# Four dot products of the next batch placed elsewhere in the vector engine's program, and V's splits put in the order of their products

**Profiler page.** One profiled execution on the slowest core, in us unless ns is written; L12 is line 12 of the kernel. 1 busy time (PEld: TensorE's weight loads), 2 busy tenths in 40 slices (PEclk: granted clock), 3 DMA queues, 4 the chain that ended last, 5 costly groups with the idle time before them and its releaser, 6 DMA issues.

```text
span 1777.9 us, 28924 instructions
## 1 busy us (share of the span) xinstructions
PE 1760.7 (99%) x8944; PEld 1499.5 (84%) x8944; DVE 1357.0 (76%) x2742; ACT 792.7 (45%) x1410; POOL 1132.3 (64%) x1197
## 2 busy tenths in 40 slices
PE   9999999999999999999999999999999999999999
PEld 7788888888888888888888888888888888888888
DVE  7777777777777777877777777778777777877765
ACT  5544444444443444444444434443444444444432
POOL 3766666666665666666666656666666666566664
PEclk9999999999999999999999999999999999999999
DMA  7255444554455554444545545445545454454432
GB/s 244 60 131 104 105 122 120 122 127 94 116 122 122 130 100 107 119 122 121 124 90 124 122 120 132 95 110 122 121 122 120 94 123 122 120 134 95 108 82 72
DMA packets 843450, 206.22 MB, mean 116 GB/s; under 512 B 790862, under 2 KB 791118, under 8 KB 843364
## 3 DMA queue, kind: packets, MB, share of 16 engines
q1 hardware_dynamic: 843364, 204.94, 49.5%
HBM read 73.75 MB, written 33.55 MB: 60 GB/s over the span
## 4 chain that ended last, share of the span: by engine, by line
PE 83%; DVE 7%; ACT 6%; issue 4%; DVEq 0%; ACTq 0%
PE bank_gv L1103 10%; PE bank_gv L1102 10%; PE bank_gv L1101 10%; PE bank_af L1101 7%; PE bank_af L1102 7%; PE bank_af L1103 7%; PE bank_s L1102 6%; PE bank_s L1101 6%; PE bank_s L1103 6%; PE bank_s L1118 5%; PE bank_s L1120 4%; PE bank_s L1121 4%; ACT xnT_hi L499 3%; DVE row L963 3%; ACT v_hi L466 2%
## 5 line engine op out<-in xcount | busy, mean ns | idle before, releaser
L452 ACT ACTIVATE row<-x_sb,offset,rstd 128x512 f32<-128x512 f32 x128 | 104.1, 814 | 287.7 <-POOL offset L651 287.7
L1101 PE MATMUL bank_gv<-xnT_hi,m_hi 128*128 128x512 f32 x512 | 199.4, 389 | 1.6 <-DVE gT_lo L946 1.6
L1101 PE MATMUL bank_gv<-wv_hi,ctx_hi 128*128 128x512 f32 x512 | 199.6, 390 | 1.2 <-DVE v_lo L758 0.9
L1101 PE MATMUL bank_af<-v_hi,gT_hi 128*128 128x512 f32 x512 | 199.9, 390 | 0.6 <-DVE v_lo L758 0.6
L1102 PE MATMUL bank_af<-v_lo,gT_hi 128*128 128x512 f32 x512 | 199.6, 390 | 0.0
L1101 PE MATMUL bank_s<-ctx_hi,gT_hi 128*128 128x512 f32 x512 | 199.3, 389 | 0.0
L1103 PE MATMUL bank_af<-v_hi,gT_lo 128*128 128x512 f32 x512 | 199.2, 389 | 0.0
L1103 PE MATMUL bank_gv<-wv_hi,ctx_lo 128*128 128x512 f32 x512 | 199.2, 389 | 0.0
L1103 PE MATMUL bank_gv<-xnT_hi,m_lo 128*128 128x512 f32 x512 | 199.2, 389 | 0.0
L1102 PE MATMUL bank_gv<-wv_lo,ctx_hi 128*128 128x512 f32 x512 | 199.2, 389 | 0.0
L1102 PE MATMUL bank_gv<-xnT_lo,m_hi 128*128 128x512 f32 x512 | 199.2, 389 | 0.0
(11 more groups left out here) (171 smaller groups left out, 4811.8 us busy)
## 6 DMA issues: line engine op xcount, KB each, us to landing
x_sb<-in_x SPq DMA_DIRECT2D x128, 256.0 KB, 3.3
ctx_raw<-in_ctxT SPq DMA_DIRECT2D x32, 1024.0 KB, 5.6
out<-x_sb SPq DMA_DIRECT2D x127, 256.0 KB, 2.3
xnT_lo<-xn_blocks SPq DMA_DIRECT2D x496, 64.0 KB, 2.1
x1T_lo<-rows_blocks SPq DMA_DIRECT2D x496, 64.0 KB, 2.1
gT_lo<-rows_blocks SPq DMA_DIRECT2D x496, 64.0 KB, 2.1
x_sb<-in_wq SPq DMA_DIRECT2D x4, 256.0 KB, 4.4
x_sb<-in_wk SPq DMA_DIRECT2D x4, 256.0 KB, 4.7
```

The lines of the kernel that those rows point to most:

```text
L452: act.activation(row[:, j % 2, :], x_sb[:, slot, j, :], ACT.Identity, bias=offset1[:, j:j + 1], scale=rstd1[:, j:j + 1]).then_inc(xn1_set, 1)
L1101: pe.matmul(bank_[:, :], l_hi, r_hi, start=(c == 0), stop=False)
```

**Old kernel.**

- time, median of 3: 1780.49 us
- the profiled execution: 1780.0 us, span 1777.9 us
- PE busy: 1760.7 us, 99%
- DVE busy: 1357.0 us, 76%
- GpSimd busy: 1132.3 us, 64%
- ScalarE busy: 792.7 us, 45%
- granted TensorE clock: 1.0

**Reference program.**

```python
xn = layernorm(x)
q, k, v = xn @ Wq.T + bq, ctx @ Wk.T + bk, ctx @ Wv.T + bv
x = x + softmax(q @ k.T) @ v
W2 = W + up_aux @ (lora_up @ (lora_down @ down_aux))
x = x + layernorm(x) @ W2.T + b
```

**Modification.** On ScalarE the high parts of V's tiles 2 and 3 come right after the FFN operand sums S3 and S4 instead of after the next batch's normalised x. On DVE V's low parts 2 and 3 are parted: one dot (tile 3) and the reciprocals stand between them, and the takes follow each other with no dot between them. Dot 0 goes behind the statistics of x's tile 0 in G's stretch, dot 1 before G's low part 3, dot 2 between V's low part 0 and the second maximum. The products of dots 0 and 1, which nobody reads, go to `xn_blocks` (`spare`), those of 2 and 3 to `row`. In the first batch the splits of Wv, the dots and the splits of P are put in another order, and V's first product waits for Wv chunk by chunk. No arithmetic is added or removed.

```diff
@@ -510,9 +510,9 @@
                     act.activation(bq_rows, bq_rows, ACT.Identity, accum_out=bqbk[:, :]).then_inc(g_bias_set, 1)
                     act.wait_ge(t_done, 2)
                     act.activation(t_out, bank_t_out[0:STACK, :], ACT.Identity).then_inc(t_hi_set, 1)
+                hi_of_g(1)
+                if first:
                     hi_of_wv(0)
-                hi_of_g(1)
-                if first:
                     hi_of_wv(1)
                     hi_of_wv(2)
                     hi_of_wv(3)
@@ -549,17 +549,18 @@
                     hi_of_sum(S1, whole_S1, SUM_S1)
                     hi_of_sum(S2, whole_S2, SUM_S2)
                     hi_of_sum(S3, whole_S3, SUM_S3)
+                if first:
+                    first_hi_of_p(2)
+                hi_of_v(2)
+                if first:
+                    first_hi_of_p(3)
+                else:
                     hi_of_sum(S4, whole_S4, SUM_S4)
+                hi_of_v(3)
                 if not last:
                     for c in range(NT):
                         hi_of_xn(c)
-                hi_of_v(2)
-                if first:
-                    first_hi_of_p(2)
-                hi_of_v(3)
-                if first:
-                    first_hi_of_p(3)
-                else:
+                if not first:
 
                     act.wait_ge(f_done, of_ffn(b - 1, FROM_S1))
                     for c in range(NT):
@@ -774,13 +775,10 @@
                 dve.tensor_scalar(minus_mean[:, :], mean_var[:, :, 0], -1.0, None, ALU.mult
                                   ).then_inc(minus_mean_set, 1)
 
-            def dot_of_x(b, slot, j):
+            def dot_of_x(b, slot, j, products):
                 if j:
                     dve.wait_ge(dot_set, count(b, j - 1))
-                elif not (isinstance(b, int) and b == 0):
-
-                    dve.wait_ge(xn_turned, count(b - 1, NT - 1))
-                dve.tensor_tensor_reduce(row[:, 2 + j % 2, :], x_sb[:, slot, j, :], u_rows[:, :], 1.0, 0.0,
+                dve.tensor_tensor_reduce(products, x_sb[:, slot, j, :], u_rows[:, :], 1.0, 0.0,
                                          ALU.mult, ALU.add, dot_u[:, j:j + 1]).then_inc(dot_set, 1)
 
             def turn(blocks, j, source, done):
@@ -903,34 +901,27 @@
                     dve.wait_ge(pT_hi_set, count(b, c))
                     lo_of(pT_lo[:, c, :], full(pT_lo[:, c, :]), pT_hi[:, c, :], pT_lo_set)
 
-                def dot_of_next(j):
-                    if not last:
-                        dot_of_x(b + 1, next_slot, j)
-
-                if first:
-                    first_lo_of_p(1)
+                if first:
+                    first_lo_of_p(2)
                 lo_of_v(b, 2)
-                if first:
-                    first_lo_of_p(2)
-                lo_of_v(b, 3)
                 if first:
                     first_lo_of_p(3)
                 for j in range(NT):
                     inverse_sum(b, j)
+                if not first:
+
+                    dve.wait_ge(x1T_lo_set, of_ffn(b - 1, LO_S1))
+                    if not last:
+                        dot_of_x(b + 1, next_slot, 3, row[:, 2, :])
+                lo_of_v(b, 3)
                 if first:
 
                     dve.wait_ge(wt_sum, 4)
                 else:
                     take(b - 1, past_slot, bank_u, 0, 0, FROM_A11)
-                    dot_of_next(0)
                     take(b - 1, past_slot, bank_a12, 0, 0, FROM_A12, TOOK_A11)
-
-                    dve.wait_ge(x1T_lo_set, of_ffn(b - 1, LO_S2))
-                    dot_of_next(1)
                     take(b - 1, past_slot, bank_u, 0, 1, FROM_S2)
-                    dot_of_next(2)
                     take(b - 1, past_slot, bank_s14, 1, 1, FROM_S1)
-                    dot_of_next(3)
                     take(b - 1, past_slot, bank_u, 1, 1, FROM_S3, TOOK_S1)
                     for c in range(NT):
 
@@ -982,10 +973,20 @@
                             dve.wait_ge(wf_done, NT)
                         turn_xn(b + 1, j)
 
+                def first_dot(of, j):
+
+                    if of == 1 and j == 0:
+                        dve.wait_ge(xn_turned, count(0, NT - 1))
+                    dot_of_x(of, of, j, row[:, 2 + j % 2, :])
+
+                def dot_of_next(j, products):
+                    if not first and not last:
+                        dot_of_x(b + 1, next_slot, j, products)
+
                 if first:
                     dve.wait_ge(u_set, 2)
-                    dot_of_x(b, slot, 0)
-                    dot_of_x(b, slot, 1)
+                    first_dot(0, 0)
+                    first_dot(0, 1)
                     dve.wait_ge(g_bias_set, NT)
                 if not first:
                     x1_and_its_stats(b - 1, past_slot, 0)
@@ -999,47 +1000,59 @@
                 if not first:
                     turn_x1(b - 1, 3)
                     stats_of_next(0)
+
+                    dve.wait_ge(xnT_in, b * MOVES)
+                    dot_of_next(0, spare[:, 0, :])
                 else:
-                    dot_of_x(b, slot, 2)
-                    dot_of_x(b, slot, 3)
+                    first_dot(0, 2)
+                lo_of_g(1)
+                if first:
+                    lo_of_t()
                     lo_of_wv(0)
-                lo_of_g(1)
-                if first:
-                    lo_of_t()
-                    lo_of_wv(1)
                 else:
                     stats_of_next(1)
                     stats_of_next(2)
                     stats_of_next(3)
                 lo_of_g(2)
                 if first:
+                    lo_of_wv(1)
                     lo_of_wv(2)
                     lo_of_wv(3)
+                    first_dot(0, 3)
                     for j in range(NT):
                         stats_of_next(j)
                 means_of_next()
+                dot_of_next(1, spare[:, 1, :])
                 lo_of_g(3)
                 if first:
                     wf_sums()
-                for j in range(NT):
-                    turn_next(j)
-                maximum(0)
+                if not first and not last:
+                    dve.wait_ge(dot_set, count(b + 1, 1))
+                turn_next(0)
+                turn_next(1)
+                if first:
+                    maximum(0)
+                turn_next(2)
+                turn_next(3)
+                if not first:
+                    maximum(0)
                 lo_of_v(b, 0)
+                if not first and not last:
+
+                    dve.wait_ge(xn_turned, count(b, NT - 1))
+                dot_of_next(2, row[:, 2, :])
                 maximum(1)
                 if not first:
                     turn_p(b, 0)
+                    if not last:
+                        dve.wait_ge(dot_set, count(b + 1, 2))
                     sum_of_x1(whole_S1, full(A21[1]), ALU.add, full(A22[1]))
-                else:
-                    dot_of_x(1, next_slot, 0)
-                    dot_of_x(1, next_slot, 1)
                 maximum(2)
                 if not first:
                     turn_p(b, 1)
                     sum_of_x1(whole_S2, whole_S1, ALU.subtract, full(A11[1]), SUM_S1)
                 else:
-                    dot_of_x(1, next_slot, 2)
-                    dot_of_x(1, next_slot, 3)
-                    first_lo_of_p(0)
+                    first_dot(1, 0)
                 maximum(3)
                 if not first:
                     turn_p(b, 2)
@@ -1048,11 +1061,17 @@
                     dve.wait_ge(p_turned, count(b - 1, 2))
                     sum_of_x1(whole_S3, full(A11[1]), ALU.subtract, full(A21[1]))
                 else:
+                    first_lo_of_p(0)
+                    first_dot(1, 1)
+                lo_of_v(b, 1)
+                if first:
+                    first_lo_of_p(1)
+                    first_dot(1, 2)
+                    first_dot(1, 3)
                     lo_of_wf(W11, 0, 0, 1)
                     lo_of_wf(W21, 1, 0, 2)
                     lo_of_wf(W22, 1, 1, 3)
-                lo_of_v(b, 1)
-                if not first:
+                else:
                     dve.wait_ge(p_turned, count(b - 1, 3))
                     sum_of_x1(whole_S4, full(A12[1]), ALU.subtract, whole_S2, SUM_S2)
 
@@ -1210,14 +1229,17 @@
                 def v(j):
                     if j == 0:
                         pe.wait_ge(ctx_lo_set, count(b, NT - 1))
-                        if first:
-                            pe.wait_ge(wv_lo_set, NT)
                     if j < 2:
                         pe.wait_ge(g_lo_set, count(b, j + 2))
                     else:
                         pe.wait_ge(v_lo_set, count(b, j - 2))
+
+                    def wv_chunk(c):
+                        pe.wait_ge(wv_lo_set, c + 1)
+
                     product(bank_gv[j % 2], lambda c: (ctx_hi[:, c, tile(j)], ctx_lo[:, c, tile(j)]),
-                            lambda c: (wv_hi[:, c, :], wv_lo[:, c, :]), v_done)
```

(22 more changed lines are left out.)

**After the run.** The edit saved 1.2% of the run time.

The kernel takes 1759.53 us after the change (median of 4 runs, 1758.53 to 1761.68) against 1780.47 us before: a ratio of 0.9884 with a 95% interval of 0.9867 to 0.9901, or 20.9 us less. The profiled execution took 1760.25 us with a span of 1758.4 us, and 1780.0 us with 1777.9 us before.

A forecast was written before the change was run, and what follows sets the result against it. The prediction took PE, busy 99% of the span, to bound the kernel, so only gaps between its matmuls could be won. Its sum was 1780.5 - 19.8 + 4.7 - 2 = 1763.4 us, 1758 to 1772 in 8 cases of 10.

The forecast's parts named there:

- this chain: In the FFN, DVE's first take comes late, behind V's low parts, which waited 3.26 us for ScalarE, and the reciprocals.
- The two gaps: PE's FFN: S2's first product 0.46 us late, S3's 0.18; both close, 0.64 us in 31 FFNs, 19.8 us.
- the second gap: PE's FFN, before S3's first product: 0.18 us late, the take that frees its bank standing behind two dots; closes.
- The price of dot 0 in G's stretch: Before G's low part 1, beside GpSimd's work, dot 0 costs 0.15 us a batch, 4.7 us in all.
- The way to slower: Dots 0 and 2 delay G's and the FFN's operands; PE loses about 1 us a batch; near 1791 us; slower 0.05.
- The first batch: Start of the kernel: the reordered first batch gives some 2 us.

**Why the prediction was right in its sum and wrong in its terms.**

**The main cause.** In the kernel before, ScalarE made V's high parts 2 and 3 behind four high parts of the next batch's x (2.18 us). DVE waited 3.26 us for them and then had to make both low parts of V, so its first take of an FFN product came late, and PE stood still in every FFN. The prediction had this chain. With ScalarE's order alone mended, and nothing changed on DVE, the kernel took 1759.61 us against 1780.57 us before, and batches went from 54.40 to about 53.67 us. The whole change took 1759.53 us, but that the two are so equal is chance: the whole change also loses 3.4 us in the first batch. With its first batch as before it took 1758.15 us, 22.3 us less than before, and ScalarE's order is worth 21.0 of these.

**The two gaps: right, and somewhat larger.** The prediction named two gaps in PE's FFN, 0.46 and 0.18 us, and said that both would close. They did. It counted 0.64 us a batch. The matmul behind each gap was also 0.07 us late, so it was 0.78 us, or 23.4 us in 30 FFNs instead of the 19.8 us forecast for 31. The last of the 31 had no gaps before either, as no next x has to be split or multiplied there: from the end of the FFN before it to its own end it was already 53.62 us.

**What closes the second gap: one of two causes.** The prediction gave it to the dots taken from between the takes. They did delay the take that frees the bank: with three dots moved away alone the kernel took 1772.36 us, 8.1 us less. But with V's order alone mended and all dots left in place it took 1758.56 us, and all but 0.05 us of the second gap closed too, since the first take came early enough to leave room for two dots. Moving the dots on top of that gave 1758.15 us, a difference smaller than the spread of either's runs; batches went from 53.66 to 53.62 us.

**The price of dot 0 in G's stretch: wrong.** The forecast took 4.7 us off the gain for it, from a dot of 1.73 us that stood beside GpSimd's work elsewhere. In place it took 0.67 to 1.18 us over 30 batches and PE lost nothing, although GpSimd was splitting ctx at the time. In the batch of the timeline the dot started at 943.95, 0.04 us ahead of GpSimd's third instruction; that one took 1.79 us instead of 1.30. So it was GpSimd that waited, and nothing needed its result soon. The way to slower that the prediction feared, dots 0 and 2 holding PE up by 1 us a batch, did not come either: dot 2 took 0.90 to 1.02 us, and the batches are 53.62 us apart.

**The first batch: the gain came, and a stall it did not count took more.** The forecast gained 2 us there and gave no row for it. The first output matmul did start 2.5 us earlier, 62.01 us against 64.52. But two dots and three low parts of the FFN weight came to stand between V's low parts 1 and 2 in DVE's program, beside GpSimd's own low parts, and the three took 5.13 us against 1.89 us before. PE waited 3.9 us for V's low part 2, and then ran at a granted clock of 0.55 for the next 6 us, so the part up to batch 1's output became 3.4 us longer. With the three low parts put earlier, and the rest of the change kept, the kernel took 1755.04 us, 4.5 us less. With the whole first batch as before it took 1758.15 us.

**Why the sum held.** The spans agree with the measured terms: 1777.9 - 23.4 + 3.4 + 0.5 = 1758.4 us, where the 0.5 us is one late output stage. The forecast of 1763.4 us for a measured 1759.53 us underrated the gain by 3.6 us, put a cost of 4.7 us where there was none, and hoped for 2 us where 3.4 us were lost. That these errors largely cancelled is luck. So is it that the time lies inside 1758 to 1772 us, near its lower end: with the stall gone the kernel took 1755.04 us, below that range.

**What to carry to other kernels.**

When an engine waits at a gap, follow the wait back one engine further before moving the gap's neighbours: here the late take was DVE's, but its cause was the place of two ScalarE instructions, and the work between the takes was only the smaller part of it. Gaps in a chain are not independent; once the first closes, recount the second before editing for it. And price an edit in the prologue like one in the loop: one batch of a different order lost 3.4 us of the 23.4 that thirty had won.

**What the runs showed of the hardware.**

**DVE and GpSimd take turns.** In the rows here a DVE instruction with both inputs in SBUF waits for the GpSimd instruction that runs, and GpSimd's next one waits for it. Timeline of GpSimd after the change, beside dot 0, which started at 943.95, and dot 3, which started at 970.01 and ended about 971.8:

```profile
942.74 1.30 POOL L626 TENSOR_TENSOR ctx_lo<-ctx_raw,ctx_hi 128x512 fp32r<-128x512 f32 x1
943.99 1.79 POOL L626 TENSOR_TENSOR ctx_lo<-ctx_raw,ctx_hi 128x512 fp32r<-128x512 f32 x1
...
968.25 3.00 POOL L639 TENSOR_TENSOR x1T_lo<-x1T_lo,x1T_hi 128x512 fp32r<-128x512 f32 x2
971.21 1.74 POOL L644 TENSOR_TENSOR gT_hi<-row,gT_hi 128x512 fp32r<-128x512 f32 x1
```

The shortest dots take 0.67 us, so dot 3 with its 1.79 us ran in its last 0.7 us, from about 971.1, where GpSimd's pair ends (971.25). That start is an estimate from these rows. GpSimd's next took 1.74 us instead of 1.30: it waited in its turn. V's low parts, which read one input from PSUM, don't pay: they took 0.67 us at 66.69 and 0.69 us at 971.87, with GpSimd busy both times. The Trainium skill, "SBUF — State Buffer", section "Who interferes with whom", states that a DVE instruction with two SBUF inputs contends with a GpSimd instruction that reads SBUF, and that issue order decides who blocks. By that rule, the trace agrees, with 0.67 us for dot 0, which came first, and 1.79 us for dot 3, which came second. A dot's extra price in these traces was therefore anything from nothing to 1.1 us, by the moment at which it started, and a single value from elsewhere doesn't give it.

**A stall of PE costs its clock too.** Windows of the kernel after in the first batch: us, busy time of PE, PEld, DVE, ACT and POOL with their instructions, granted clock, DMA share and GB/s:

```profile
60.00:66.00 6.00, 3.53 (x16) 2.59 (x14) 6.00 (x5) 3.10 (x6) 6.00 (x5) 1.00 0.25 48
66.00:68.00 2.00, 0.58 (x1) 0.50 (x2) 2.00 (x6) 0.00 (x0) 2.00 (x2) 0.65 1.00 333
68.00:74.00 6.00, 6.00 (x16) 4.43 (x15) 2.64 (x10) 0.36 (x1) 3.27 (x8) 0.55 0.10 38
74.00:80.00 6.00, 6.00 (x28) 4.92 (x28) 4.75 (x12) 3.35 (x6) 1.18 (x3) 1.00 0.00 0
```

and of the kernel with the weight's low parts earlier:

```profile
68.00:74.00 6.00, 6.00 (x28) 4.99 (x27) 3.88 (x9) 3.06 (x6) 3.29 (x9) 1.00 0.15 58
```

PE stood idle from 63.5 to 67.4 us. The granted clock fell to about half, that is from 2.4 to 1.2 GHz, and matmuls of 512 columns started 0.43 us apart instead of 0.23 until about 73.5: 2.9 us more on top of the wait. With a stall of 0.33 us the clock stayed at 1.00. The Trainium skill, "TensorE: Matmul & The Clock Gate", section "What's actually happening", states that the clock has these two levels and that recent busyness sets them; the trace agrees, with 0.43 and 0.23 us.

**P's move is sometimes the last to come.** With the FFN's gaps gone, the transposed blocks of P are in some batches the last to arrive, and the output starts late by 0.4 to 0.5 us, once by 1.1 us in the run of ScalarE's order alone. The profiled execution of the kernel before has no such late start. The runs of after spread over 3.2 us, those of before over 0.5 us; that these late starts make the spread is not shown.
